# A gated recurrence whose new state reaches TensorE as two terms instead of as one sum

### Which function is being tuned?

```python
def step(h, xs):
    xzt, xrt, xht = xs
    z = sigmoid(xzt + h @ U_z + vz)
    r = sigmoid(xrt + h @ U_r + vr)
    hh = tanh(xht + r * h @ U + vh)      # the candidate: (r * h) @ U
    h_new = (1.0 - z) * h + z * hh       # kept term + added term
    return (h_new, h_new)
...
x = x + _L0(cond, x, ...)                # x, h: 8 x 256 x 256 and 8 x 256
```

### What does the change do?

The sum of the two terms of the new state is no longer split as one. The kept term (1 - z)*h and the added term z*hh are each split into a high and a low f16 part, and TensorE multiplies the four parts separately. R and Z receive the high part of the kept term first, then the parts of the added term and the low part of the kept one. VectorE's two fused scans (`fma`), which formed the new state in f16 and in f32, are replaced by plain products, two subtractions and one addition. `between(u, 0)` now stands before the kept term is formed, and `between(u, 1)` before x is updated.

```diff
@@ TensorE, chunk0
-                    h16 = hs16[:, :, 1]
-                    pe.wait_ge(h_hi_ready, t + 1)
-                    gate_products(R, U0h, U0l, h16, 0, "hi")
-                    pe.wait_ge(h_lo_ready, t + 1)
+                    pe.wait_ge(kept_hi_ready, t + 1)
+                    gate_products(R, U0h, U0l, kept_hi, 0, "hi")
+                    gate_products(Z, U0h, U0l, kept_hi, 1, "hi")
+                    pe.wait_ge(added_hi_ready, t + 1)
+                    gate_products(R, U0h, U0l, hh_, 0, "hi")
+                    pe.wait_ge(kept_lo_ready, t + 1)
+                    gate_products(R, U0h, U0l, kept_lo, 0, "lo")
+                    pe.wait_ge(added_lo_ready, t + 1)
                     gate_products(R, U0h, U0l, hl_, 0, "lo").then_inc(r_psum, 1)
-                    gate_products(Z, U0h, U0l, h16, 1, "hi")
+                    gate_products(Z, U0h, U0l, hh_, 1, "hi")
+                    gate_products(Z, U0h, U0l, kept_lo, 1, "lo")
                     gate_products(Z, U0h, U0l, hl_, 1, "lo").then_inc(z_psum, 1)
@@ ScalarE, chunk0
-                    nc.scalar.activation(fma_m[:, :, 1], Z, ACT.Sigmoid, scale=UNSCALE).then_inc(z_sig, 1)
+                    nc.scalar.activation(gz[:, :], Z, ACT.Sigmoid, scale=UNSCALE).then_inc(z_sig, 1)
...
-                    nc.scalar.activation(fma_ab[:, :, 0], H, ACT.Tanh, scale=UNSCALE).then_inc(hh_tanh, 1)
+                    nc.scalar.activation(h_new, H, ACT.Tanh, scale=UNSCALE).then_inc(hh_tanh, 1)
@@ VectorE, chunk0
-                    h, new = hs32[:, u % 2, :, 1], hs32[:, (u + 1) % 2]
+                    h, new = hs32[:, u % 2], hs32[:, (u + 1) % 2]
...
                     nc.vector.tensor_tensor(rhl[:, :], rh32, rhh[:, :], ALU.subtract).then_inc(rh_lo_ready, 1)
+                    between(u, 0, t0, c)
 
                     dve.wait_ge(z_sig, t + 1)
-                    nc.vector.scalar_tensor_tensor(fma_ab[:, :, 1], fma_m[:, :, 1], 1.0, h, ALU.subtract, ALU.mult,
-                                                   reverse0=True).then_inc(zh_ready, 1)
-                    between(u, 0, t0, c)
+                    for dst in (h_kept, kept_hi):
+                        ins = nc.vector.scalar_tensor_tensor(dst, gz[:, :], 1.0, h, ALU.subtract, ALU.mult, reverse0=True)
+                    ins.then_inc(kept_hi_ready, 1)
                     dve.wait_ge(hh_tanh, t + 1)
-                    dve.wait_ge(zh_ready, t + 1)
-                    fma(flat3(hs16[:, :, :])).then_inc(h_hi_ready, 1)
-                    fma(flat3(new)).then_inc(h_32_ready, 1)
+                    nc.vector.tensor_tensor(hh_, gz[:, :], h_new, ALU.mult).then_inc(added_hi_ready, 1)
+                    nc.vector.tensor_tensor(h_added, gz[:, :], h_new, ALU.mult).then_inc(added_32_ready, 1)
+                    dve.wait_ge(kept_hi_ready, t + 2)
+                    nc.vector.tensor_tensor(kept_lo, h_kept, kept_hi, ALU.subtract).then_inc(kept_lo_ready, 1)
+                    dve.wait_ge(added_32_ready, t + 1)
+                    nc.vector.tensor_tensor(hl_, h_added, hh_, ALU.subtract).then_inc(added_lo_ready, 1)
+                    nc.vector.tensor_tensor(new, h_added, h_kept, ALU.add).then_inc(h_32_ready, 1)
+                    between(u, 1, t0, c)
                     dve.wait_ge(h_32_ready, t + 2)
-                    nc.vector.tensor_tensor(hl_, new[:, :, 1], hs16[:, :, 1], ALU.subtract).then_inc(h_lo_ready, 1)
                     xs = X[:, :, bass.ds(t * B, B)]
-                    nc.vector.tensor_tensor(xs, xs, halves(new[:, :, 1]), ALU.add).then_inc(x1_added, 1)
+                    nc.vector.tensor_tensor(xs, xs, halves(new), ALU.add).then_inc(x1_added, 1)
                     if u == CH - 1:
                         dve.wait_ge(x1_added, t + 1)
-                    between(u, 1, t0, c)
```

More of the change, by code:

```diff
@@ L145, in build @@
         gr, gz = sb("gr", [P, K * B]), sb("gz", [P, K * B])
-        fma_m, fma_ab = (temp(2 * K * B).rearrange("p (j s) -> p j s", s=2) for _ in range(2))
+        h_new, h_kept, h_added = (temp(K * B) for _ in range(3))
         cell_mul, cell_add, cells = (stage[:, 0, n * 4 * K * B:(n + 1) * 4 * K * B].rearrange("p (j s) -> p j s", s=4)
@@ L153, in build @@
         fg_sum, o_sum = sb("fg_sum", [P, 2 * K, B]), sb("o_sum", [P, K, B])
-        hs32, hs16 = temp(4 * K * B).rearrange("p (i j s) -> p i j s", i=2, s=2), sb("hs16", [P, K * B, 2], F16)
+        hs32, kept_parts = temp(2 * K * B).rearrange("p (i j) -> p i j", i=2), sb("kept_parts", [P, 2, K * B], F16)
+        kept_hi, kept_lo = kept_parts[:, 0, :], kept_parts[:, 1, :]
         h32 = stage[:, 1, 0:CH * K * B].rearrange("p (k n) -> p k n", k=K)
@@ L191, in build @@
         rh_hi_ready, rh_32_ready, rh_lo_ready = sem("rh_hi_ready"), sem("rh_32_ready"), sem("rh_lo_ready")
-        h_hi_ready, h_32_ready, h_lo_ready = sem("h_hi_ready"), sem("h_32_ready"), sem("h_lo_ready")
-        zh_ready, x1_added = sem("zh_ready"), sem("x1_added")
+        added_hi_ready, added_32_ready, added_lo_ready = sem("added_hi_ready"), sem("added_32_ready"), sem("added_lo_ready")
+        kept_hi_ready, kept_lo_ready = sem("kept_hi_ready"), sem("kept_lo_ready")
+        h_32_ready, x1_added = sem("h_32_ready"), sem("x1_added")
         last_info, x0_hi_ready, x1_hi_ready = sem("last_info"), sem("x0_hi_ready"), sem("x1_hi_ready")
@@ L711, in _ @@
             nc.vector.memset(eps[:, :], EPS)
-            nc.vector.memset(fma_m, 0.0)
             for t in (decay_m, decay_a, info, kept, one_first, chunk_f, chunk_one):
@@ L720, in _ @@
             nc.vector.memset(hs32, 0.0).then_inc(h_32_ready, 1)
-            nc.vector.memset(hs16[:, :, :], 0.0).then_inc(h_hi_ready, 1)
-            nc.vector.memset(hl_, 0.0).then_inc(h_lo_ready, 1)
+            nc.vector.memset(kept_hi, 0.0).then_inc(kept_hi_ready, 1)
+            nc.vector.memset(kept_lo, 0.0).then_inc(kept_lo_ready, 1)
+            nc.vector.memset(hh_, 0.0).then_inc(added_hi_ready, 1)
+            nc.vector.memset(hl_, 0.0).then_inc(added_lo_ready, 1)
             dve.wait_ge(in_w0, 16)
@@ L753, in _ @@
                 .then_inc(u0_ready, 1)
-            def fma(out_):
-                return nc.vector.tensor_tensor_scan(out_, flat3(fma_m), flat3(fma_ab), 0.0,
-                                                    ALU.mult, ALU.add)
             def x1_lo(t):
```

### What did one profiled run look like?

The page is one execution under the profiler, slowest core; times in us unless marked ns, Lnnn a source line. Parts: engine busy times, 40 slices in busy tenths (PEclk is TensorE's granted clock), DMA queues, the critical chain, the costliest instruction groups (busy, mean ns, idle before and its releaser), DMA issues.

```text
span 1269.9 us, 59079 instructions
## 1 busy us (share of the span) xinstructions
PE 1129.8 (89%) x24226; PEld 1004.1 (79%) x24226; DVE 1001.3 (79%) x5063; ACT 646.6 (51%) x3070; POOL 28.5 (2%) x44
## 2 busy tenths in 40 slices
PE   5888888888888888885499999999999999999975
PEld 5777777777777777774488888898888899999864
DVE  5688888888888888888877777777787777777767
ACT  3444444444444444443466666666666666666621
POOL 0000000000000000000000000000000000000044
PEclk8555555555555555555599999999999999999977
DMA  5110000000000000000000000000000000000002
GB/s 184 28 27 12 25 25 25 25 13 24 25 25 25 14 23 25 25 11 23 2 3 3 4 3 3 3 3 3 3 3 3 3 3 3 3 4 3 3 10 59
DMA packets 10081, 22.48 MB, mean 18 GB/s; under 512 B 1976, under 2 KB 4160, under 8 KB 9920
## 3 DMA queue, kind: packets, MB, share of 16 engines
q1 hardware_dynamic: 9920, 20.22, 5.4%
HBM read 18.12 MB, written 2.10 MB: 16 GB/s over the span
## 4 chain that ended last, share of the span: by engine, by line
PE 46%; DVE 32%; ACT 15%; issue 5%; DMA 0%; SPq 0%; DVEq 0%; ACTq 0%
PE bank L334 24%; PE bank L312 7%; ACT early L681 7%; PE bank L502 6%; DVE early L1039 5%; PE bank L493 4%; DVE early L1033 4%; DVE stage L1008 4%; DVE hs L756 4%; ACT pre L612 3%; DVE fg_sum L998 3%; ACT stage L660 2%; PE bank L463 2%; PE bank L457 2%; DVE o_sum L998 1%
## 5 line engine op out<-in xcount | busy, mean ns | idle before, releaser
L502 PE MATMUL bank<-Sh,early 128*128 128x256 f16 x1136 | 239.1, 280 | 25.3 <-DVE early L1039 23.4
L493 PE MATMUL bank<-early,Sh 128*128 128x128 f16 x2272 | 238.7, 223 | 0.0
L334 PE MATMUL bank<-hs,early 128*128 128x8 f16 x4096 | 187.3, 169 | 53.9 <-DVE hs L756 51.3
L334 PEld LDWEIGHTS bank<-hs,early 128*128 128x128 f16 x4096 | 149.2, 105 | 94.2 <-DVE hs L756 90.0
L493 PE MATMUL bank<-early,Sl 128*128 128x128 f16 x1136 | 209.0, 223 | 0.0
L681 ACT ACTIVATE early<-bank,eb1s 128x128 f32<-128x128 f32 x568 | 170.0, 355 | 38.7 <-PE bank L493 38.4
L493 PEld LDWEIGHTS bank<-early,Sh 128*128 128x128 f16 x2272 | 186.0, 99 | 0.5
L457 PE MATMUL bank<-h_parts,Sl 128*128 128x8 f16 x3072 | 152.3, 167 | 20.6 <-DVE h_parts L1012 19.7
L457 PEld LDWEIGHTS bank<-h_parts,Sl 128*128 128x128 f16 x3072 | 120.5, 97 | 56.7 <-DVE h_parts L1012 50.7
L502 PE MATMUL bank<-Sl,early 128*128 128x256 f16 x568 | 158.3, 279 | 0.0
L653 ACT ACTIVATE stage<-fg_sum 128x32 f32<-128x32 f32 x256 | 59.3, 232 | 189.9 <-DVE fg_sum L998 189.9
(11 more groups left out here) (151 smaller groups left out, 2387.4 us busy)
## 6 DMA issues: line engine op xcount, KB each, us to landing
stage<-in_split SPq DMA_DIRECT2D x32, 384.0 KB, 3.2
X<-in_xT SPq DMA_DIRECT2D x4, 512.0 KB, 8.5
out<-rows_last SPq DMA_DIRECT2D x16, 128.0 KB, 2.4
pre<-in_w SPq DMA_DIRECT2D x1, 768.0 KB, 4.3
pre<-in_c SPq DMA_DIRECT2D x1, 768.0 KB, 6.7
pre<-in_u SPq DMA_DIRECT2D x1, 768.0 KB, 7.4
early<-in_eb SPq DMA_DIRECT2D x1, 640.0 KB, 3.9
stage<-in_split SPq DMA_DIRECT2D x1, 256.0 KB, 3.4
```

What stands on the lines that cost most here:

```text
L334: last = nc.tensor.matmul(psum[:, m, :], w[:, gate, k, m * P:(m + 1) * P], a[:, k * B:(k + 1) * B], start=False, stop=False, skip_group_ch ...
L493: last = nc.tensor.matmul(out_, w[:, m, cols], x[:, h, k, :], start=k == 0 and n == 0, stop=k == K - 1 and n == 2)
L502: last = nc.tensor.matmul(acc, part[:, t % 2, j, :], w[:, m, f * D:(f + 1) * D], start=f == 0 and n == 0, stop=False, skip_group_check=True)
```

### What were the times without the change?

| | kernel before |
|---|---|
| time, median of three | 1270.44 us |
| the profiled execution's own time | 1271.96 us |
| its span in the trace | 1269.9 us |
| TensorE matmul busy | 1129.8 us, 89% |
| VectorE busy | 1001.3 us, 79% |
| ScalarE busy | 646.6 us, 51% |
| matmul instructions | 24226 |
| mean granted TensorE clock, share of full | 0.744 |

### What happened to the run time?

The edit cost 6.8% of the run time.

The changed kernel takes 1356.22 us, median of four executions (1355.98 to 1357.97), against 1271.27 us before (1270.0 to 1273.14). The ratio is 1.0679, with a 95% interval of 1.0666 to 1.0692: 85 us slower, outside the range that was forecast. The prediction had the sign and about a quarter of the size.

A forecast was written before the change was run, and what follows sets the result against it. TensorE was taken as the largest part of the first recurrence's ring of engines; 256 x (0.75 x 0.16 - 0.25 x 0.10) = +24 us gave 1294 us, range 1256 to 1335 us.

The forecast's parts named there:

- 24 more matmuls a step: First recurrence, TensorE: 24 added products of 8 columns, 0.027 us each, add 0.65 us a step.
- +0.16 us: First recurrence, steps u = 1 to 6, those with projections: each step was taken to get 0.16 us longer.
- a kept term that comes up to 0.2 us late in some steps: VectorE, first recurrence: kept term stands behind a 0.45 us scan, costing up to 0.2 us more in some steps.
- the credit of 0.10 us for the other two: First recurrence, the two steps of eight without projections: each was taken to get 0.10 us shorter.
- the gap in which TensorE waited for tanh and the new state: TensorE, each step: a 0.53 us wait; 0.34 us of projections plus 16 kept products need 0.77 us, +0.24 us.
- its pure work of 2.30 us: TensorE, a step with projections: 60 x 0.027 + 12 x 0.057 = 2.30 us, +0.10 us.
- The 0.1 us that the forecast took off the candidate products: TensorE, candidate: the low part of r*h arrives in time, returning about 0.1 us of 0.41 us.
- The way to a faster kernel: TensorE: denser work lifts granted clock from 0.50 to full, saving about 0.3 us a step, near 1235 us; chance faster 0.19.
- filled to 1.67 us: TensorE, steps u = 1 to 6: 24 gate products, 6 projections and 12 candidate products run 1.67 us in a row.

### Why was the prediction wrong?

The forecast was 1294 us, 24 us slower, with an upper end of 1335 us. Measured were 1356.22 us, 85 us slower.

**The main cause, which the sum left out: the length of TensorE's repeated code.** The forecast priced 24 more matmuls a step as time on TensorE and in no other way. But TensorE runs the recurrence as a loop over two chunks of eight steps, and its body grew from 732 matmuls to 1116, with their weight loads from 1464 to 2232 instructions. In the changed kernel each of the 13 jumps back is followed by a stop of over 3 us in which TensorE waits for nothing that the profile shows (3.31 us in one, with its data already there), and the 13 steps concerned take 5.33 to 6.96 us instead of 2.47. With the loop of TensorE alone written out the kernel took 1310.75 us: 45.5 of the 85 us are this. The cross-check from the other side: the old kernel with its products unchanged, but a body of four chunks, took 1288.3 us against 1270.45, with a long step at each of its 6 jumps. In the old kernel with its own body no jump left a long step.

That the stop is a fetch of code is read from three things together. The instruction queue moved 158 packets in the recurrence against 16 before, and between 85 and 545 us of the old kernel, where all its 13 jumps fall, none at all. Each of the 13 stops, and each of the 6 in the old kernel with the long body, contains a packet of that queue. And written out, where 139 packets are fetched but no jump is taken, TensorE lost 0.5 us to such stops. The Trainium skill, "Runtime: NRT & Kernel Launch", section "Instruction fetch mechanics", says in one sentence: "A taken branch whose target isn't in the current 2-page window forces a DMA fetch of the target page before execution can continue". The runs agree with the fetch at the jump. They do not agree with a window of two pages, which at the section's 256 instructions a page would be 512: the body of 1464 instructions jumped back 13 times without a stop and without a fetch, and here the measurement decides. The same section states 128 KiB, 2048 instructions, for TensorE's instruction memory. The runs agree with that as far as they go: 1464 instructions without a stop, 2232 and 2928 with one. Where between 1464 and 2232 the limit lies, no run here shows.

**The steps without projections: a gain was forecast where there was a loss.** For the six steps of eight with projections the forecast put +0.16 us, and this allowed for a kept term that comes up to 0.2 us late in some steps, because VectorE does other work ahead of it. That was close: with the loop written out these six took 0.13 us more on average, 0.04 us of it from the late kept term. The step of the forecast that failed is the credit of 0.10 us for the other two, as if nothing stood in the way there. The last step of a chunk has a VectorE piece of 0.43 us just ahead of the kept term and went from 2.19 to 2.47 us. The first step of a chunk has four bias products of 128 columns, 0.45 us, where the others have projections, and went from 2.29 to 2.55 us. These two steps account for about 24 us of the error (an estimate: 64 steps, 0.27 us slower on average instead of 0.10 us faster). With the kept term put back ahead of VectorE's other work, loop written out, the last step of a chunk took 2.13 us, and the whole kernel 1290.56 us instead of 1310.75: 20.2 us, 0.08 us a step on average. The first step then still took 2.52 us; with products of zeros in the old kernel it took 2.43 us. So most of its loss is TensorE's added work, and the last 0.09 us was not taken apart.

**TensorE's added work: right in its mechanism, and near in size.** The forecast said that the projections and the kept products no longer fit into the gap in which TensorE waited for tanh and the new state, and that its pure work of 2.30 us would set the step. With the kept term early, or with products of zeros in the old kernel, steps 3 to 6 take 2.24 us and only TensorE stands in the chain of waits: 60 small products at 0.026 us and 12 projections at 0.057 us. The 0.1 us that the forecast took off the candidate products came too: twelve of them take 0.30 us instead of 0.41. The six products of 128 columns that prepare the bias, 0.11 us each, were left out of the sum; the two of them in step 1 of each chunk make it 2.45 us long. In all, 24 products of zeros added to the old kernel in the same places, VectorE's work unchanged and the loop written out, cost 21.3 us. The changed kernel with both other causes removed stands at 20.1 us above the old one. So with the kept term early, nothing is left of a gain: the added term does reach TensorE as a plain product instead of a scan, but TensorE is still busy with the kept products when it comes (in one step of that kernel it is there at 409.55 us, and TensorE gets to it at 409.73 us). What did shrink is the one step where that path still counts, 2.13 against 2.19 us.

The loop, the place of the kept term and the rest are 45.5, 20.2 and 20.1 us. That they add up to the whole loss is no check, since they are differences between one kernel and the next; the check of the last one is the kernel with the zeros, at 21.3 us. The place of the kept term was tried only with the loop written out.

**The way to a faster kernel did not open.** It was that denser work would raise the granted clock and halve the projections. The record after does say 1.00 in the recurrence where it said 0.50, and the time is unmoved: six projections took 0.34 us in both. The old kernel with the zeros has 1.00 there and the changed one with the kept term early 0.50, and both take 2.24 us for a step of TensorE's work. What the forecast rested on, the 0.50 of one execution, was no property of the kernel before. Of the old kernel's seven executions beside the experiments four have a mean recorded clock of 0.992 or 0.993 and three of 0.745 to 0.752, and two of them, 1270.45 us at 0.992 and 1270.51 us at 0.747, show that the record says nothing of the time.

### What carries over to other kernels?

Before work is added inside a hardware loop of TensorE, count the instructions of its body, weight loads included: here a body of 1464 cost nothing at a jump back, and bodies of 2232 and 2928 cost a stop of over 3 us at every one. The remedy that was measured is to write the loop out. A wait named "issue" with a regular period is the sign; divide the period by the loop's. Doing part of a computation early, as more and smaller products, pays only if the engine is idle at that moment and still has room after its other queued work; here, in a step whose engine was filled to 1.67 us ahead of a gap of 0.53 us, with 0.34 us of that gap already used, 0.65 us of new products had no room. And whatever is to be early must stand ahead of the filler work in the queue of the engine that makes it.

### What did the runs show of the hardware that was not expected?

The recorded clock and TensorE's pace can part. In the changed kernel both stretches below carry a granted clock of 1.00, the first in the first recurrence, the second in the stage of the second one (windows view: stretch, then busy time and instructions of PE, PEld, DVE, ACT, POOL; clock, DMA share, GB/s):

```profile
150.00:350.00 200.00, 178.75 (x5433) 172.09 (x5431) 147.54 (x1041) 73.89 (x351) 0.00 (x0) 1.00 0.09 24
800.00:803.00 3.00, 2.98 (x73) 2.51 (x70) 2.31 (x12) 1.83 (x9) 0.00 (x0) 1.00 0.00 0
```

But products of 64 columns follow each other every 0.057 us in the first recurrence (six in 0.34 us, as in the kernel before, where the record says 0.50) and every 0.03 us in the later stage, as the starts of the timeline there show:

```profile
800.49 0.19 PE L314 MATMUL bank<-x_parts,Sh 128*128 128x64 f16 x1
800.52 0.19 PE L314 MATMUL bank<-x_parts,Sl 128*128 128x64 f16 x1
800.55 0.22 PE L314 MATMUL bank<-x_parts,Sh 128*128 128x64 f16 x2
800.61 0.19 PE L314 MATMUL bank<-x_parts,Sl 128*128 128x64 f16 x1
```

So the pace in the first recurrence was the slow one of the two in every run, whatever the record said. The Trainium skill, "TensorE: Matmul & The Clock Gate", section "Part 1: The HAM clock gate", warns that the trace events of the clock throttle have been "observed to be unreliable"; the runs here agree. From its rule for back-to-back matmuls, columns over 1.2 GHz at the low clock and over 2.4 GHz plus about 2.5 ns at the high one, an estimate for 64 columns is 53 and 29 ns, close to the 57 and 30 ns measured. Products of 8 columns took 0.026 us each in the first recurrence: an eighth of the columns for nearly half of the 0.057 us. So the cost of such small products goes with their number far more than with their columns.

What a stop adds to a step was not the same everywhere: 3.3 us on average in the changed kernel and 2.8 us in the old one with a body of four chunks. The two stops of the changed kernel with two packets (4.9 and 4.6 us) are part of this: without them its average is 3.1 us. Why they needed a second packet, and what makes the rest of the difference, was not tried.
